# The second attention's opening in another order: keys and queries of the second group first, values round the first column scores

**Profiler page.** One profiled execution on the slowest core, in us unless ns is written; L12 is line 12 of the kernel. 1 busy time (PEld: TensorE's weight loads), 2 busy tenths in 40 slices (PEclk: granted clock), 3 DMA queues, 4 the chain that ended last, 5 costly groups with the idle time before them and its releaser, 6 DMA issues. The chain is left out here.

```text
span 263.6 us, 4217 instructions; the slowest of 8 cores (256.8 to 263.6 us)
## 1 busy us (share of the span) xinstructions
PE 218.5 (83%) x1609; PEld 154.8 (59%) x1609; DVE 180.9 (69%) x383; ACT 95.2 (36%) x152; POOL 36.1 (14%) x37
## 2 busy tenths in 40 slices
PE   8379999995007999999899959998498876899993
PEld 2269999964004656556456625655266652688883
DVE  3559999997786999999996556587255644242342
ACT  1316100032112554444654221745445581233130
POOL 2310000000002000000000020346364472000000
PEclk9959999999655999999999999999755556799999
DMA  6645851000635000000000000214300000000001
GB/s 134 194 149 154 228 133 37 0 2 0 68 91 188 12 2 1 0 2 0 0 1 2 0 9 2 55 40 124 56 0 3 3 4 0 2 0 2 0 2 40
DMA packets 17291, 11.49 MB, mean 44 GB/s; under 512 B 9571, under 2 KB 14835, under 8 KB 17267
## 3 DMA queue, kind: packets, MB, share of 16 engines
q1 hardware_dynamic: 12566, 10.63, 15.2%
q10 hardware_dynamic: 4704, 0.58, 1.4%
HBM read 9.81 MB, written 1.38 MB: 42 GB/s over the span
## 5 line engine op out<-in xcount | busy, mean ns | idle before, releaser
L993 PE MATMUL banks<-row_memory,w_hi 128*128 128x256 f16 (+1 forms) x264 | 56.4, 324 | 0.0
L259 PE MATMUL banks<-w_hi 128*128 128x512 f16 x71 | 23.4, 478 | 22.0 <-PEq L896 17.9
L1019 PE MATMUL banks<-w_hi,arena 128*128 128x256 f16 x192 | 35.1, 273 | 1.4 <-DVE arena L1070 1.3
L993 PEld LDWEIGHTS banks<-row_memory,w_hi 128*128 128x128 f16 x264 | 26.1, 99 | 14.1 <-ACT row_memory L946 0.9
L993 PE MATMUL banks<-row_memory,w_lo 128*128 128x256 f16 (+1 forms) x132 | 32.0, 325 | 0.0
L1070 DVE TENSOR_TENSOR arena<-arena 128x512 f16<-128x512 f32 x24 | 16.5, 688 | 22.0 <-ACT arena L960 22.0
L259 PEld LDWEIGHTS banks<-w_hi 128*128 128x128 f16 x71 | 7.9, 117 | 33.0 <-issue 28.8
L953 ACT ACTIVATE arena<-banks,c_ge 128x512 f32<-128x512 f32 x24 | 16.3, 681 | 28.0 <-PE banks L993 28.0
L396 ACT ACTIVATE w_hi<-wf 128x1024 f16<-128x1024 f32 x12 | 12.7, 1057 | 34.1 <-DVE wf L377 24.4
L654 PE MATMUL banks<-arena,con 128*128 128x128 f32 x208 | 25.0, 275 | 0.0
L654 PEld LDWEIGHTS banks<-arena,con 128*128 128x128 f32 x208 | 24.0, 192 | 0.0
(11 more groups left out here) (169 smaller groups left out, 354.6 us busy)
## 6 DMA issues: line engine op xcount, KB each, us to landing
arena<-in_b_qkv_t SPq DMA_DIRECT2D x1, 1280.0 KB, 6.4
arena<-in_gate_scale_t SPq DMA_DIRECT2D x4, 256.0 KB
arena<-in_up_scale_t SPq DMA_DIRECT2D x4, 256.0 KB
arena<-in_down_scale_t SPq DMA_DIRECT2D x4, 256.0 KB
row_memory<-in_x SPq DMA_DIRECT2D x4, 128.0 KB, 3.3
con<-in_consts SPq DMA_DIRECT2D x1, 512.0 KB, 16.8
row_memory<-in_x_rows SPq DMA_DIRECT2D x1, 512.0 KB, 14.6
xna<-scratch SPq DMA_DIRECT2D x4, 128.0 KB
```

The lines of the kernel that those rows point to most:

```text
L259: nc.tensor.matmul(o, w_hi[0][:, F - P:F], w_hi[0][:, F - ROWS:F], start=True, stop=True)
L993: ins = nc.tensor.matmul(o[:, g * rows:(g + 1) * rows][:, cols], w[:, c:c + P], xx[:, kt, cols], start=n == 0, stop=n == 3 * KT - 1)
L1019: ins = nc.tensor.matmul(down_tile(j), v[i % R][:, g * rows + j * P:g * rows + (j + 1) * P], w[:, c:c + D], start=False, stop=end and v is ...
```

**Old kernel.**

| What | Value |
|---|---|
| Time, median of 3 | 263.92 us |
| Time of the profiled execution | 265.33 us |
| Span of its slowest core (core 1) | 263.6 us |
| Spans of the 8 cores | 256.8 to 263.6 us |
| Mean granted clock of core 1 | 0.882 |
| TensorE matmuls busy | 218.5 us (83%) |
| VectorE (DVE) busy | 180.9 us (69%) |
| ScalarE (ACT) busy | 95.2 us (36%) |
| GpSimd (POOL) busy | 36.1 us (14%) |

**Computes.**

```python
x = x + attn_a(layernorm(x))
x = x + ffn(layernorm(x))
x = x + attn_b(layernorm(x))      # the stage of the change
x = x + ffn(layernorm(x))

def attn_b(h):                    # h: 4 x 512 x 256, hd = 16
    q, k, v = split(h @ w_qkv.T + b_qkv)            # 16 heads
    q = q * cos + rotate_half(q) * sin
    k = k * cos + rotate_half(k) * sin
    scores = where(causal, q @ k.T / sqrt(16), lowest)
    return softmax(scores) @ v
```

**Patch.** Turn 2 is projected right after turn 1, where the values were. Turn 3 is projected after the first two heads' row scores, as soon as all picked heads are copied out, into one bank (5) instead of two. The four value tiles are projected two before and two after the first column scores; VectorE takes them out in two parts, the rotation of turn 3 is split round the low part of the first maxima, and ScalarE and GpSimd split the values after the first probabilities. The queue of transfers sends spill 2 ahead of the first maxima, and spill 3 and the keys' stack of group 1 ahead of the second. The filling matmuls at the head of the loop go from 4 to 2.

```diff
--- before.py
+++ after.py
@@ -1125,7 +1125,9 @@
 
         def turn_bank(t, swap):
 
-            return bank((0, 2, 6, 6)[t] + swap)
+            if t == 3:
+                return bank(5)[:, swap * OWN:(swap + 1) * OWN]
+            return bank((0, 2, 6)[t] + swap)
 
         def turn_of(t):
 
@@ -1239,11 +1241,11 @@
                             sp.dma_start(qs[65 + lo:66 + lo, 2 * q:2 * q + 2, :].rearrange(
                                 "o n (t r) -> o (n t) r", r=P), mxh[:, q % 2, lo, :]).then_inc(max_in, 16)
 
+                    spill_out(2)
                     max_row(0)
-                    spill_out(2)
-                    max_row(1)
                     spill_out(3)
                     stack(2)
+                    max_row(1)
                     stack(3)
                     for q in range(2, NH // 2):
                         max_row(q)
@@ -1257,16 +1259,16 @@
                     pool.wait_ge(s["b_heads_set"], 1)
                     pool.wait_ge(s["b_pads_set"], 1)
                     for t in range(4):
-                        if t == 2:
-                            pool.wait_ge(s["b_vhi_ready"], 1)
-                            nc.gpsimd.tensor_tensor(va[:, :, :, HD:2 * HD], vf, va[:, :, :, 0:HD], ALU.subtract
-                                                    ).then_inc(s["b_vlo_ready"], 1)
                         w = wide(turn_of(t)[1])
                         pool.wait_ge(s["b_hi_ready"], t + 1)
                         nc.gpsimd.tensor_tensor(rl[:, t, 0:w], qf[:, t, 0:w], rh[:, t, 0:w], ALU.subtract
                                                 ).then_inc(s["b_lo_ready"], 1)
 
                     for n in range(NH):
+                        if n == 1:
+                            pool.wait_ge(s["b_vhi_ready"], 1)
+                            nc.gpsimd.tensor_tensor(va[:, :, :, HD:2 * HD], vf, va[:, :, :, 0:HD], ALU.subtract
+                                                    ).then_inc(s["b_vlo_ready"], 1)
                         pool.wait_ge(s["b_phi_ready"], n + 1)
                         if n >= PR:
                             pool.wait_ge(s["b_av_done"], n - PR + 1)
@@ -1296,13 +1298,13 @@
                     parts_hi(1)
 
                     for k, (which, n) in enumerate(PICK_ORDER):
+                        if k == len(PICK_ORDER) - 1:
+                            parts_hi(2)
                         act.wait_ge(s["b_picked"], k + 1)
                         dst = ks[0:4 * HD, n] if which else qs[0:4 * HD, n:n + 2].rearrange("p n r -> p (n r)")
                         nc.scalar.copy(dst, pick_bank(which, n)[0:4 * HD]).then_inc(s["b_picked_out"], 1)
-                    act.wait_ge(s["b_v_out"], 1)
-                    act.wait_ge(s["b_heads_set"], 1)
-                    nc.scalar.copy(va[:, :, :, 0:HD], vf).then_inc(s["b_vhi_ready"], 1)
                     max_hi(0)
+                    parts_hi(3)
                     def probabilities(n):
                         act.wait_ge(s["b_kq_ready"], n + 1)
                         if n >= PR:
@@ -1316,12 +1318,13 @@
                             act.wait_ge(s["b_av_done"], n - PR + 1)
                         nc.scalar.copy(ph[n % PR], pt[n % PR]).then_inc(s["b_phi_ready"], 1)
 
-                    parts_hi(2)
                     probabilities(0)
+                    max_hi(1)
                     probabilities_hi(0)
                     probabilities(1)
-                    max_hi(1)
-                    parts_hi(3)
+                    act.wait_ge(s["b_v_out"], 1)
+                    act.wait_ge(s["b_heads_set"], 1)
+                    nc.scalar.copy(va[:, :, :, 0:HD], vf).then_inc(s["b_vhi_ready"], 1)
                     probabilities_hi(1)
                     max_hi(2)
                     for n in range(2, steps):
@@ -1358,11 +1361,14 @@
 
                     project(0)
                     project(1)
-                    for j in range(RT):
-                        ins = three(bank(6 + j // 2)[:, (j % 2) * D:(j % 2 + 1) * D],
-                                    lambda a, kt: (xh, xl)[a][:, kt, j * P:(j + 1) * P],
-                                    lambda a, kt: (wb_hi, wb_lo)[a][:, kt, 4, :])
-                    ins.then_inc(s["b_v_ready"], 1)
+                    project(2)
+
+                    def project_values(j):
+
+                        three(bank(6 + j // 2)[:, (j % 2) * D:(j % 2 + 1) * D],
+                              lambda a, kt: (xh, xl)[a][:, kt, j * P:(j + 1) * P],
+                              lambda a, kt: (wb_hi, wb_lo)[a][:, kt, 4, :]).then_inc(s["b_v_ready"], 1)
+
                     for k, (which, n) in enumerate(PICK_ORDER):
 
                         pe.wait_ge(s["b_rope_sum"], 4 if which and n >= 2 else 2)
@@ -1423,7 +1429,8 @@
 
                         if n == 0:
 
-                            pe.wait_ge(s["b_rope_sum"], 8)
+                            pe.wait_ge(s["b_v_out"], 1)
+                            pe.wait_ge(s["b_vlo_ready"], 1)
                             pe.wait_ge(s["b_pads_set"], 1)
                         if n % CHUNK == 0 and n >= 2 * CHUNK:
                             pe.wait_ge(s["b_o_read"], n // CHUNK - 1)
@@ -1443,21 +1450,23 @@
                     row_scores(0)
                     row_scores(1)
 
-                    pe.wait_ge(s["b_v_out"], 1)
-                    project(2, (0,))
+                    pe.wait_ge(s["b_picked_out"], len(PICK_ORDER))
+                    project(3)
                     max_turn(0)
-                    project(2, (1,))
                     row_scores(2)
                     row_scores(3)
+                    pe.wait_ge(s["b_rope_sum"], 6)
+                    for j in range(2):
+                        project_values(j)
+                    pe.wait_ge(s["b_rope_sum"], 8)
                     column_scores(0)
-
-                    pe.wait_ge(s["b_rope_sum"], 6)
-                    project(3)
+                    for j in range(2, RT):
+                        project_values(j)
+                    max_turn(1)
                     column_scores(1)
-                    max_turn(1)
                     for n in range(steps):
                         if n == 0:
-                            keep_clock(bank(3), 4)
+                            keep_clock(bank(3), 2)
                         if n in FILLED:
                             keep_clock(bank(3), FILLED[n])
                         if n % 2 == 0 and 2 <= n and n // 2 + 1 < NH // 2:
@@ -1483,7 +1492,7 @@
                         nc.vector.tensor_tensor(in_order(xl[:, kt, :]), by_core(bank(6 + kt)),
                                                 in_order(xh[:, kt, :]), ALU.subtract
                                                 ).then_inc(s["xt_lo_ready"], 1)
-                    def rope(t):
+                    def rope_sums(t):
 
                         g, which = turn_of(t)
                         w = wide(which)
@@ -1495,23 +1504,28 @@
                                 o, src = (v.rearrange("p (c k) -> p c k", k=OGRP) for v in (o, src))
                             nc.vector.scalar_tensor_tensor(o, src, bqk[:, which, swap, g:g + 1], tab,
                                                            ALU.add, ALU.mult).then_inc(s["b_rope_sum"], 1)
+
+                    def rope_add(t):
+
+                        w = wide(turn_of(t)[1])
                         dve.wait_ge(s["b_rope_sum"], 2 * t + 2)
                         nc.vector.tensor_tensor(qf[:, t, 0:w], qf[:, t, 0:w], rsin[:, t, 0:w], ALU.add
                                                 ).then_inc(s["b_rope_ready"], 1)
 
-                    def values_out():
-
-                        dve.wait_ge(s["b_v_ready"], 1)
-                        for j in range(RT):
+                    def values_out(tiles):
+
+                        for j in tiles:
+                            dve.wait_ge(s["b_v_ready"], 2 * (j // 2) + 2)
                             ins = nc.vector.scalar_tensor_tensor(
                                 vf[:, j],
                                 bank(6 + j // 2)[:, (j % 2) * D:(j % 2 + 1) * D].rearrange(
                                     "p (n c) -> p n c", c=HD), 2.0 ** -(X_EXP + WB_EXP), bv[:], ALU.mult, ALU.add)
-                        ins.then_inc(s["b_v_out"], 1)
-
-                    rope(0)
-                    rope(1)
-                    values_out()
+                        if tiles[-1] == RT - 1:
+                            ins.then_inc(s["b_v_out"], 1)
+
+                    for t in range(3):
+                        rope_sums(t)
+                        rope_add(t)
 
                     def maxima(n):
 
@@ -1545,12 +1559,15 @@
 
                     maxima(0)
                     maxima(1)
+                    dve.wait_ge(s["b_qk_projected"], 8)
+                    rope_sums(3)
                     max_lo(0)
-                    rope(2)
+                    rope_add(3)
                     maxima(2)
                     maxima(3)
-                    rope(3)
```

(2 more changed lines are left out.)

**Outcome.** Change in run time: -1.5%.

The changed kernel takes 259.42 us (median, 259.02 to 260.92), where the kernel before takes 263.92 us; the ratio is 0.9845, with a 95% interval of 0.9812 to 0.9877. That is 4.5 us less: the kernel is faster, clear of the noise, though by less than 2%. Some executions of a kernel fall in a slower state of the chip, with a lower granted clock on one group of four cores or on both, so all ratios here are worked out over the fast executions alone and need not be the quotient of the medians beside them.

The account below looks back on a forecast made before the run. A chain through all four stages sets the time, with TensorE in front in the second attention's opening. 263.9 - 3.3 = 260.6 us, 0.5 to 1 us given back, a possible clock gain weighed in: 259.8 us, range 255.0 to 264.6 us.

Parts of the forecast that it names:

- The wait of 3.3 us is removed from the path: Opening of the second attention: TensorE's wait for the row maxima's transfer goes, about 3.3 us less, 263.9 to 260.6 us.
- The late values hold the first product and give back 0.5 to 1 us: Second attention, first product with the probabilities: the values come late and hold it, giving back 0.5 to 1 us.
- Four in ten that the clock stays at 1.00, worth 3 to 6 us; otherwise TensorE's pauses lose it: Second attention's loop of some 30 us: full clock might give 3 to 6 us, chance 4 in 10; frequent pauses could lose it.
- The other side: late values make TensorE wait, the clock falls earlier, 265.5 us: Before the first product: late values leave TensorE waiting, the clock falls earlier than now, 265.5 us; chance of slower 0.20.

**Why the prediction was right.**

**The main cause.** The second attention's TensorE used to stand idle for 3.3 us, waiting for the third pair of row maxima, because the transfer that brings them came behind the stacking of the second group's keys and queries. The change moves that stacking some 3 to 5 us earlier, and the wait is gone. This is shown by the kernel before with its engines' work untouched and only the group's transfers made early: it takes 259.45 us, against 259.42 us for the change, where the kernel before took 264.55 us beside the one and 263.92 us beside the other. The reverse also shows: the changed kernel with the old order of transfers gets a wait of 2.3 to 3.4 us back and takes 262.73 us. About a third of the gain, 1.47 of 4.80 us in the stage, comes behind the wait, where the granted clock falls later.

**"The wait of 3.3 us is removed from the path": right.** The stretch of the stage from the first head's probabilities to the fifth's, in which the wait lay, went from 13.34 to 9.57 us by the medians over the eight cores, 3.77 us less. The trace of before (core 1) shows how the wait was made:

```profile
172.98 1.30 SPq L1239 DMA_DIRECT2D arena<-mxh  x2
175.36 0.20 PE L1415 MATMUL banks<-arena 67*128 67x64 f16 x1 [0.31 <-DMA arena<-mxh]
...
181.68 0.27 ACT L1292 ACTIVATE mxh<-banks 4x128 f16<-4x128 f32 x1 [2.05 <-PE banks L1403]
188.43 0.21 PE L1415 MATMUL banks<-arena 67*128 67x64 f16 x1 [3.27 <-DMA arena<-mxh]
```

The high part of the third maxima was ready at 181.95 us, but SyncE was still issuing stacks and sent it at 184.67 us, 2.7 us late. It then took until 188.43 us, 3.8 us, to reach TensorE, with the transfer engines 76% busy; the first pair, with the transfer engines 7% busy at 172 to 176 us, was there 2.4 us after its issue (172.98 to 175.36 us). In the changed kernel (core 5) the third high part is ready at 180.43 us and sent at 180.53 us, and TensorE does not wait for it:

```profile
180.16 0.27 ACT L1294 ACTIVATE mxh<-banks 4x128 f16<-4x128 f32 x1 [0.81 <-PE banks L1409]
```

The Trainium skill ("DMA: Bandwidth & Descriptors", section "Queues, rings and completion order") says that SyncE and ScalarE each own one row of rings on the same transfer engines, and that on each engine descriptors are consumed in ring order. The second delay, 3.8 us against 2.4 us, agrees with that; the first comes from the order of the program alone.

**"The late values hold the first product and give back 0.5 to 1 us": the place was wrong, and the size at its lower end.** TensorE had no long wait for the values: its waits before the products add up to 1.9 us on the slowest core before and after alike, and the kernel with the values in their old place and the transfers early has a stage of 63.18 us, no shorter than the 62.98 us with the late values. What is given back, 0.51 us, lies before the first probabilities. Both halves of the change have a part in it: with nothing moved but transfers, a spill ahead of the first maxima, 0.34 us is lost there, and with the new order on the engines and the old queue 0.26 us.

**"Four in ten that the clock stays at 1.00, worth 3 to 6 us; otherwise TensorE's pauses lose it": the mechanism was right, and the outcome lay between the two cases.** The clock did not hold through the loop, yet it fell later. The fifth probabilities now come at full clock (2.4 GHz), and it goes to 0.50 (1.2 GHz) 7 to 8 us further on. From the fifth head's probabilities to the end of the stage that saves 34.27 - 32.80 = 1.47 us. With the wait kept but filled by 14 matmuls the same stretch takes 32.84 us, so TensorE's idleness in the wait accounts for this term. What ends the full clock now is one pause of 2.2 us, in which TensorE needs the maxima of head 11 and VectorE is first taking out four heads' rows (one multiplication of 1.27 us among them); on all eight cores the clock falls in that pause or at most 0.4 us after it. With that pause and the one four steps later filled by 8 matmuls each, the stretch takes 30.22 us and the kernel 257.34 us. The 3 to 6 us named for a clock that holds were the right size: 34.27 - 30.22 = 4.05 us, though there too it falls before the stage ends. The Trainium skill ("TensorE: Matmul & The Clock Gate", section "Why this matters for your kernels") warns that long idle gaps between bursts of matmuls put the array back to half rate. The runs agree for the wait of 3.3 us; the pause of 2.2 us is shorter than the gaps that the page warns of, and there the measurement decides.

**"The other side: late values make TensorE wait, the clock falls earlier, 265.5 us": did not happen.** On the slowest core the clock was 1.00 from 176 to 188 us and fell 37 us into the stage, where before it fell after 32 us.

**The sum.** +0.51 to the first probabilities, -3.77 to the fifth, -1.47 behind it: -4.73 us by the medians of the stretches, -4.80 by the median of the stage, and -4.5 us in the kernel's time. The forecast of 259.8 us was 0.4 us off. It took 3.3 us for the wait (3.77 measured), 0.5 to 1 us for the payback (0.51), and so, with 0.75 us for that, a clock term weighed by its chance of 263.9 - 3.3 + 0.75 - 259.8 = 1.55 us (1.47). That the last two agree is luck: 1.55 us is a mean of two cases, all of 3 to 6 us or nothing, and neither came about; that the clock would hold until a later pause was not forecast as a case of its own. The payback, too, came out of another cause than the one named.

**What to carry to other kernels.**

A small transfer that something waits for shares its queue with the large ones. Look up when its data was ready and when it was issued, and move the large transfers' data earlier until they are out before it; here moving the computation alone kept a wait of 2.3 to 3.4 us and won about 0.8%. The place in the queue alone, and the maxima sent ahead of the stacks in the kernel before, were not run. A wait on TensorE costs twice if the granted clock falls in it or right behind it: count its own length (3.3 us here), and the slower loop behind it (1.47 us). Once one idle stretch is removed, look for the next pause at which the clock falls, for the second part of the gain stops there.

**What had not been expected.**

A pause of 2.2 us was enough to lose the full clock in this loop, though TensorE had worked 3.5 of 4 us before it. It does not act at the same moment everywhere: in the kernel before with early transfers the clock outlasts the same pause on three of the eight cores, falls 1.5 to 2.1 us after its end, and the rest of the stage takes 31.8 to 32.0 us on them instead of 32.8. Eight filling matmuls of 0.22 us in each of two such pauses gave 2.58 us back from the fifth probabilities on (32.80 to 30.22 us), which is more than the 1.47 us that this change won from the clock. How much of that each of the two places gives was not measured.
